# A graph kernel whose first norm, routing and last norm are rebuilt in chunks, with W_gc and W_res applied in the first norm

**Trace summary.** One profiled execution on the slowest core, in us unless ns is written; L12 is line 12 of the kernel. 1 busy time (PEld: TensorE's weight loads), 2 busy tenths in 40 slices (PEclk: granted clock), 3 DMA queues, 4 the chain that ended last, 5 costly groups with the idle time before them and its releaser, 6 DMA issues. The chain is left out here.

```text
span 7848.3 us, 92407 instructions
## 1 busy us (share of the span) xinstructions
PE 3708.6 (47%) x18826; PEld 2402.3 (31%) x18826; DVE 3800.0 (48%) x7089; ACT 2032.9 (26%) x3769; POOL 4371.0 (56%) x4046
## 2 busy tenths in 40 slices
PE   6111110777733333356655662445555570788910
PEld 3101100333300000044444441333333360677710
DVE  8000000888899999955555557322222242111127
ACT  0000000333399999711111110000000021222201
POOL 1777776677645555467777771777777504111141
PEclk9555555999966666677777775677767685999955
DMA  0000000333311010044555564533333501888831
GB/s 10 15 8 9 9 6 10 70 85 85 87 55 30 27 30 27 28 86 91 90 90 90 89 89 86 202 92 92 91 92 92 77 0 61 250 260 262 267 101 43
DMA packets 370907, 644.14 MB, mean 82 GB/s; under 512 B 102199, under 2 KB 234684, under 8 KB 370845
## 3 DMA queue, kind: packets, MB, share of 16 engines
q0 software_dynamic: 166464, 327.16, 20.9%
q1 hardware_dynamic: 197180, 284.34, 11.3%
q10 hardware_dynamic: 7200, 32.03, 1.0%
HBM read 506.89 MB, written 136.38 MB: 82 GB/s over the span
## 5 line engine op out<-in xcount | busy, mean ns | idle before, releaser
L108 POOL DMA_INDIRECT slots_by_target<-pay,target_slot x831 | 964.8, 1161 | 660.1 <-PE OE L889 426.8
L967 POOL DMA_INDIRECT rowsS<-hyperedge_rows,idxS x928 | 1041.1, 1122 | 404.6 <-issue 251.0
L1318 POOL DMA_INDIRECT rows<-h_table,idx x928 | 965.0, 1040 | 521.5 <-issue 263.5
L108 POOL DMA_INDIRECT slots_by_source<-pay,source_slot x831 | 865.0, 1041 | 452.6 <-issue 452.6
L1336 PE MATMUL pm<-rows,ohT 128*128 128x257 f32 x1856 | 683.2, 532 | 801.9 <-issue 536.6
L1336 PEld LDWEIGHTS pm<-rows,ohT 128*128 128x128 f32 x1856 | 471.4, 266 | 1013.7 <-issue 925.1
L889 PE MATMUL OE<-Pb,xs 128*32 128x512 f32 (+1 forms) x2352 | 410.9, 863 | 737.1 <-DVE xs L753 496.3
L592 PE MATMUL running<-onehot_edge,onehot_node 128*128 128x512 bf16 (+1 forms) x2784 | 573.1, 355 | 226.0 <-DVE onehot_edge L573 70.8
L1020 PE MATMUL pmS<-rowsS,ohS 128*128 128x256 f32 x1856 | 626.4, 497 | 54.0 <-DVE rowsS L1141 31.6
L734 DVE SCALAR_TENSOR_TENSOR Pb<-negative_b,ai,low 128x1251 f32<-128x1251 f32 x392 | 585.6, 1514 | 13.9 <-ACT low L820 13.9
L1352 DVE TENSOR_TENSOR ohT<-iota,edgesT 128x512 f32<-128x512 f32 x232 | 161.2, 696 | 840.6 <-issue 460.5
(11 more groups left out here) (307 smaller groups left out, 6093.5 us busy)
## 6 DMA issues: line engine op xcount, KB each, us to landing
w<-in_L_gnn_w_dram SPq DMA_DIRECT2D x322, 512.0 KB
negative_log_counts<-log_counts ACTq DMA_DIRECT2D x49, 625.5 KB
negative_log_counts<-no_edge POOLq DMA_DIRECT2D x49, 625.5 KB
log_counts_in<-negative_log_counts SPq DMA_DIRECT2D x49, 625.5 KB
expert_inputs<-zeroE SPq DMA_DIRECT2D x23, 896.0 KB
xt<-expert_inputs SPq DMA_DIRECT2D x161, 128.0 KB, 2.9
expert_outputs<-ye POOLq DMA_DIRECT2D x161, 128.0 KB, 3.7
rowsS<-hyperedge_rows,idxS POOLq DMA_INDIRECT x928
```

The lines of the kernel that those rows point to most:

```text
L108: self.pool.indirect_dma_start(self.table[:, :], bass.IndirectOffsetOnAxis(ap=self.slot[:, c:c + 1], axis=0), self.pay[:, c, :], None, bou ...
L967: pool.indirect_dma_start(rows[:, n % B, q, :], None, k.OEB[:, :], bass.IndirectOffsetOnAxis(ap=idx[:, n * Q + q:n * Q + q + 1], axis=0), ...
L1318: pool.indirect_dma_start(rows[:, n % B, q, 0:FEAT], None, k.H[:, :], bass.IndirectOffsetOnAxis(ap=idx[:, n * Q + q:n * Q + q + 1], axis=0 ...
```

**Starting point.**

| what | value |
|---|---|
| time, median of 3 runs (lowest to highest) | 7826.37 us (7823.47 to 7828.74) |
| the profiled execution's own time | 7850.15 us |
| its span in the trace | 7848.3 us |
| granted TensorE clock, mean over the span | 0.713 |
| busy, share of the span: TensorE matmul, VectorE, ScalarE, GpSimd | 47%, 48%, 26%, 56% |
| first norm: the multiply by rD starts, first gather issued | 4774.44, 4913.05 us |
| gather: last gather issued, last sums added from | 6237.26, 6258.58 us |
| dispatch: first and last scatter issued | 6542.86, 6678.70 us |
| combine: first gather issued | 7504.59 us |
| last norm: loads of gamma and beta issued from | 7680.09 us |

**Task.**

```python
x = _layernorm(x + hypergraph(x))
h = x * rsqrt(deg_out)[:, None]
m = segment_sum(h[src], dst) * rsqrt(deg_in)[:, None]
x3 = m @ W_gc + b_gc + (x @ W_res + b_res)
logits = x3 @ Wg + bg                     # top 2 of 64, softmax of the two
buf = zeros((E * CAP + 1, D)).at[slot].set(x3[tok])   # slot = expert * CAP + rank
core = sum of gate * (gelu(buf @ w1 + b1) @ w2 + b2)[slot]
y = x3 + core
y = (y - mean(y, 0)) * rsqrt(var(y, 0) + 1e-5) * gamma + beta
out = _layernorm(x + y)
```

**Patch.** The edges of `h_table`'s gather are linear in its rows, so W_gc is applied to the rows before they are gathered. The first norm now makes, chunk by chunk, the multiply by rD, the statistics (`bn_stats`, `bn_aggr`), the norm, two transposes per tile and both products; it writes `h_table` (x @ W_gc, scaled) and a new table `residual_rows` (x @ W_res + biases). The edges, their tile table and the zeros of `big2` are prepared there too, and the gather phase starts with the indirect DMAs. `expert_inputs` becomes 64 experts by 1024 slots plus one tile (67.1 MB filled with zeros in 64 DMAs, 49 of them released one by one by the sums), so a row's slot is known without the counts of the other experts. Routing adds the residual rows, makes logits, choice, rank and slot per chunk of 7 tiles, and scatters a chunk from `big2` as soon as its slots stand. Dispatch and combine are no phases of their own any more: the combine gathers (six buffers, indices straight from `gather_slot`) run within the last norm, whose column sums are made on TensorE tile by tile behind them.

```diff
-MT = ...; ZCOLS = 7 * FEAT
+SLOTS = EXPERTS * CAP; ZCOLS = 2048
 def phase_messages_back (end)
-            o(dve.tensor_tensor(k.big1[...], k.big1[...], k.rD[...] (broadcast), ALU.mult))
 def phase_first_norm
+        @block.gpsimd
+            pool.wait_ge(s_e, 32)
+            pool.tensor_copy(k.idxT[:, :], k.edgesT[:, :, 1]).then_inc(s_gi, 1)
+            pool.memset(k.big2[:, :, :], 0.0).then_inc(s_gi, 1)
+        @block.tensor
+            def turn(t):
...
+                for c in range(2):
+                    last = pe.transpose(pT[:, u, c * P:(c + 1) * P], k.big1[:, t, c * P:(c + 1) * P], k.ident[:, :])
+            def multiply(t):
...
+                pe.matmul(pX[:, u, 1, 0:FEAT], k.ones[0:2, :], bias[:, :], start=True, stop=False)
+                for m in range(2):
+                    for c in range(2):
+                        last = pe.matmul(pX[:, u, m, 0:FEAT], xT[:, u, c, :], Wc[:, c, m * FEAT:(m + 1) * FEAT],
+                                         start=(c == 0 and m == 0), stop=(c == 1))
+        @block.scalar    per tile: copy(t) of pT to xT, then
+                act.activation(hs[:, r % 2, c, :], pX[:, t % 2, 0, 0:FEAT], ACT.Copy, scale=dsq[:, t:t + 1]).then_inc(s_h, 1)
+                act.activation(rs[:, r % 2, c, :], pX[:, t % 2, 1, 0:FEAT], ACT.Copy).then_inc(s_r, 1)
+        @block.vector
+            def statistics(r):
+                o(dve.tensor_tensor(yh, yh, k.rD[...] (broadcast), ALU.mult))
+                o(dve.tensor_tensor(y, y, xc[:, r % 2, :, :], ALU.add))
+                for t in range(r * K, (r + 1) * K):
+                    last = dve.bn_stats(st[:, t, :], k.big1[:, t, :])
...
+            def normalise(r):
...
+                for t in range(r * K, (r + 1) * K):
+                    y = k.big1[:, t, :]
+                    dve.tensor_scalar(y, y, mv[:, t, 0:1], rstd[:, t:t + 1], ALU.subtract, ALU.mult).then_inc(s_n, 1)
 def phase_gather
-            for c in range(MT * FEAT // ZCOLS):
+            with sp.Fori(0, NTILE) as i:
+                sp.wait_ge(s_mm, i * (B * Q // 2) + 2)
+                sp.sem_inc(idle["sp"], 1)
+                sp.dma_start(flat[:, bass.ds(i * ZCOLS, ZCOLS)], zero[:, :]).then_inc(s_zf, 16)
+            for c in range(NTILE, SLOTS * FEAT // (P * ZCOLS)):
                 sp.dma_start(flat[:, c * ZCOLS:(c + 1) * ZCOLS], zero[:, :]).then_inc(s_zf, 16)
-            dve.tensor_copy(idx[:, :], edges[:, :, 1]).then_inc(s_idx, 1)
-            dve.memset(k.big2[:, :, :], 0.0).then_inc(s_m0, 1)
 def phase_route
+            for r in range(NR):                                   # GpSimd
+                pool.wait_ge(s_idx, r + 1)
+                for t in range(r * G, (r + 1) * G):
+                    for j in range(2):
+                        pool.indirect_dma_start(k.xbuf[:, :], bass.IndirectOffsetOnAxis(ap=sidx[:, t, j:j + 1], axis=0),
+                                                k.big2[:, t, 0:FEAT], None, bounds_check=bound,
+                                                oob_is_err=False).then_inc(s_sc, 16)
+            mix(0)                                                # VectorE
+            for r in range(NR):
+                if r + 1 < NR:
+                    mix(r + 1)          # x3 = m * din + residual rows, per tile
+                choose(r)               # 2 choices, T, running counts over 7 tiles
+                if r:
+                    place(r - 1)        # slot of each choice -> sidx
 def phase_experts
+                at = sp.value_load(tab[0:1, bass.ds(t + 2 * P, 1)], min_val=0, max_val=SLOTS // P)
-                sp.dma_start(xt[:, u, :], k.xbuf[bass.ds(t * P, P), :]).then_inc(s_lx[u], 16)
+                sp.dma_start(xt[:, u, :], k.xbuf[bass.ds(at * P, P), :]).then_inc(s_lx[u], 16)
 def phase_last_norm
+            for t in range(NTILE):                                # GpSimd
+                if t >= B:
+                    pool.wait_ge(s_add, 2 * (t - B + 1))
+                for j in range(2):
+                    pool.indirect_dma_start(rows[:, t % B, j, :], None, k.ybuf[:, :], ...)
...
+            pool.wait_ge(s_off, 1)
+            for r in range(NR):
+                x = k.big1[:, r * K:(r + 1) * K, :]
+                pool.tensor_tensor(x, x, offset[...] (broadcast), ALU.add).then_inc(s_xo, 1)
+                pe.matmul(pc[:, 1, 0:FEAT], w[:, :], k.big2[:, t, 0:FEAT], ...)     # TensorE, per tile
+                pe.matmul(pc[:, 2, 0:FEAT], w[:, :], sq[:, t % S, :], ...).then_inc(s_sum, 1)
+            def statistics(r):                                    # VectorE, once the column sums stand
+                o(dve.tensor_tensor(y, y, scale[...] (broadcast), ALU.mult))
+                dve.wait_ge(s_xo, r + 1)
+                o(dve.tensor_tensor(x, x, y, ALU.add))
+                ... bn_stats and bn_aggr per tile, then ScalarE's root and its final scale and shift per tile
-PHASES = [..., phase_gather, phase_route, phase_dispatch, phase_experts, phase_combine, phase_last_norm]
+PHASES = [..., phase_gather, phase_route, phase_experts, phase_last_norm]
```

More of the change, by code:

```diff
@@ L1238, in _ @@
+            act.wait_ge(s_dg, 1)
+            act.activation(dsq[:, :], dsq[:, :], ACT.Sqrt).then_inc(s_dq, 1)
+            root(0)
+            act.wait_ge(s_dq, 2)
+            for t in range(NTILE):
+                if t % K == 0 and t // K + 1 < NR:
+                    root(t // K + 1)
+                copy(t)
+                if t:
+                    scale(t - 1)
+            scale(NTILE - 1)
         @block.vector
@@ L1250, in _ @@
[L1250 to L1255, removed]
@@ new lines, in statistics @@
+                o(last)
+                for t in range(r * K, (r + 1) * K):
+                    last = dve.bn_aggr(mv[:, t, :], st[:, t, :])
+                o(last)
+                o(dve.tensor_scalar(rstd[:, sl], mv[:, sl, 1], EPS_LN, None, ALU.add))
+                dve.sem_inc(s_v, 1)
+            def normalise(r):
+                sl = slice(r * K, (r + 1) * K)
+                dve.wait_ge(s_sd, r + 1)
+                o(dve.reciprocal(rstd[:, sl], rstd[:, sl]))
+                for t in range(r * K, (r + 1) * K):
+                    y = k.big1[:, t, :]
+                    dve.tensor_scalar(y, y, mv[:, t, 0:1], rstd[:, t:t + 1], ALU.subtract, ALU.mult).then_inc(s_n, 1)
@@ L1323, in _, with sums @@
         def _(pe):
+            pe.wait_ge(s_m0, 1)
+            def sums(i, u):
+                n = i * B + u
+                pe.wait_ge(s_oh, n + 1)
+                pe.wait_ge(s_g[u], i * (16 * Q) + 16 * Q)
+                pe.sem_inc(idle["pe"], 1)
+                for q in range(Q):
+                    g = q // 2
+                    if q % 2 == 0:
+                        pe.wait_ge(s_add, n * (Q // 2) + g + 1)
+                        pe.sem_inc(idle["pe"], 1)
+                    last = pe.matmul(pm[:, (u % 2) * (Q // 2) + g, 0:FEAT + 1], oh[:, u, q, :], rows[:, u, q, :],
+                                     start=(q % 2 == 0), stop=(q % 2 == 1))
+                    if q % 2:
+                        last.then_inc(s_mm, 1)
             with pe.Fori(0, NI // B) as i:
                 for u in range(B):
[L1326 to L1339, removed]
+                    sums(i, u)
         @block.vector
@@ L1503, in transpose3, with logits @@
+            def logits(t):
+                r, i = t // G, t % G
                 pe.wait_ge(s_x3T, t + 1)
-                pe.sem_inc(idle["pe"], 1)
+                if i == 0 and r >= 2:
+                    pe.wait_ge(s_L, r - 1)
                 for c in range(2):
-                    last = pe.transpose(p3[:, u, c * P:(c + 1) * P], x3[:, u, c * P:(c + 1) * P], k.ident[:, :])
-                last.then_inc(s_tr3, 1)
-            def multiply(t, u):
-                pe.wait_ge(s_sT, t + 3)
-                pe.wait_ge(s_x3, t + 1)
-                pe.sem_inc(idle["pe"], 1)
-                for c in range(4):
-                    last = pe.matmul(pX[:, u, 0:FEAT], sT[:, u, c, :], Wc[:, c, :], start=(c == 0), stop=(c == 3))
-                last.then_inc(s_mm, 1)
@@ L1517, in logits @@
-            def logits(t, u):
-                pe.wait_ge(s_x3T, t + 3)
-                pe.wait_ge(s_L, t + 1)
-                pe.sem_inc(idle["pe"], 1)
-                for c in range(2):
-                    last = pe.matmul(pL[:, u, 0:E], x3T[:, u, c, :], Wg[:, c, :], start=(c == 0), stop=(c == 1))
-                last.then_inc(s_lg, 1)
-            def step(t, u, one, two, three):
-                if one:
-                    transpose(t + 2, u)
-                if three:
-                    transpose3(t, u)
-                if two:
-                    multiply(t + 1, 1 - u)
-                if three:
-                    logits(t, u)
@@ L1534, in _, with ranks @@
-            skewed(pe, step)
-            pe.wait_ge(s_A, 1)
-            for r in range(NTILE // G):
-                rhs = T[:, r * G:(r + 1) * G, :].rearrange("p i e -> p (i e)")
```

(118 more changed lines are left out.)

667 lines of the change are left out of this document (319 added, 348 removed).

**Predicted.** Four stages behind the hypergraph part follow one another, so each counts in full: first norm +47, gather +10, routing and dispatch -250, combine and last norm -119, in sum -312 us, giving 7514 us; range 7450 to 7575 us, faster 0.96.

**Effect.** The edit saved 3.0% of the run time.

| | before | after |
|---|---|---|
| time, median (lowest to highest), same chip | 7834.1 us (7823.47 to 7860.21), 8 runs | 7599.77 us (7578.0 to 7617.83), 8 runs |
| ratio, 95% interval | | 0.9698 [0.9679, 0.9717] |
| profiled execution, its span | 7850.15, 7848.3 us | 7607.69, 7605.9 us |
| granted TensorE clock, mean | 0.713 | 0.727 |

The kernel became 3.0% faster, as forecast in direction. The forecast of 7514 us was 86 us too low, and its range ended at 7575. Of the 86 us, 78 are a change smaller than forecast (234 us between the medians, not 312); the other 8 are the kernel before, which took 7834.1 us beside the changed one and 7826.37 us in the three runs that the forecast started from.

The account below looks back on a forecast made before the run.

Parts of the forecast that it names:

- First norm, +47 forecast: First norm: TensorE sets the pace, 2.9 us per tile, 141 us for 49 tiles; about 185 us instead of 139.
- Gather, +10 forecast: Gather stage: the fill grows from 21.1 to 67.1 MB, most of the new fill spread out; 10 us more.
- The rival: Gather held by its transfers: tripled fill slows each of 928 gathers by 0.4 us, 371 us, ending near 7875; slower 0.03.
- The forecast's own 10 us: Gather: matmul records, 99 in the burst's 87 us against 429 in 300 us, were read as TensorE lagging about 10 us.
- Routing and dispatch, -250 forecast: Last sums to last scatter: 420 us becomes 170, scatters starting once two chunks are chosen, about 40 us in.
- 98 scatters at 1.27 us plus some contention, about 130 us: Routing's scatters beside later choices: 98 at 1.27 us each plus some contention from the busy VectorE, about 130 us in all.
- Combine and last norm, -119 forecast: Final 344 us becomes 225: gathers' idle part falls from 74.9 to some 30 us, column sums hidden, chunked end 95 us.
- The column sums hide under the gathers: Last norm: column sums run hidden under the combine gathers, which are busy for 99.3 us and idle for some 30.
- 95 forecast: Chunked end of the last norm: 95 us, not free of VectorE waits behind GpSimd's large add.
- Experts, 0 forecast: Expert stage: the experts stay as they were, no change in time.

**Why the prediction was right in direction and 86 us too optimistic.**

**The main cause of the gain.** Routing and dispatch fell from 418.2 to 200.6 us, nine tenths of the 242 us between the two profiles. With the scatters held until all slots stood, and nothing else changed, they took 271.2 us. So 71 us of the 218 come from scattering a chunk while later ones are chosen. The other 147 come from a shorter path, nearly all of it in front of the scatters: 282.4 us before, of which TensorE worked for some 160 and the choice over all rows took the other 120, and 141.7 with the scatters held. Two things shorten it, the products with W_gc and W_res moved to the first norm and the choice made chunk by chunk beside the logits; no run separates them, and the first norm is 46 us longer for the products. The second part of the gain is the combine run inside the last norm, from 343.7 to 258.0 us.

**First norm, +47 forecast, +46 measured: right.** TensorE is busy for 48.98 of 50 us there and sets the pace. The estimate took its matmul durations from a stretch at the granted clock 1.00, and the new stage ran at 0.90 to 1.00 from about 4800 us on, in all five profiles with both products. The forecast gave no reason for that clock, so this part is luck: with the W_res product left out, TensorE was busy for 50.00 of 50 us but stayed at 0.50, and the stage took 211.8 us, longer with less work.

**Gather, +10 forecast, +5 measured: right.** The rival (fill traffic slows each of 928 gathers by 0.4 us, 371 us in all) did not happen. With the fill cut from 67.1 to 22 MB the gather took 1326.1 us against 1327.9. The stage ran at 137 GB/s where it had run at 91, and kept its 1.42 us per gather. The forecast's own 10 us don't follow from its rows: 99 matmul records in 87 us, against 429 in 300, are a lag of 17 to 18 us, and the kernel before had that lag as well.

**Routing and dispatch, -250 forecast, -218 measured: mechanism right, size off by 32 us.** The step that failed is "98 scatters at 1.27 us plus some contention, about 130 us". They took 154.4 us. Held until all slots stood, they took 129.5 us, so 25 us are the price of running them beside the choices. 20 of these are one wait: from 6368 to 6400, beside the scatters, TensorE made about one tile's logits in 7 to 13 us, at the granted clock 0.50 from 6369 on. VectorE stood idle for 20 us for them, the slots came late, and GpSimd then waited 19.9 us for slots. The other 5 are the scatters themselves, busy for 106.2 us instead of 100.6; the kernel before needed 95.2, so the forecast's "some contention", 5 to 6 us, turned out as 11. More than half of the 11 is two scatters that took 4.10 and 4.06 us instead of 0.97, in the GpSimd timeline after:

```profile
6461.36 4.10 POOL L1576 DMA_INDIRECT expert_inputs<-big,scatter_slot  x1 [0.30 <-issue]
...
6468.32 4.06 POOL L1576 DMA_INDIRECT expert_inputs<-big,scatter_slot  x1 [0.30 <-issue]
```

Each began 0.2 us after a VectorE operation with two inputs in SBUF over 3136 elements (the second such operation at 6468.11):

```profile
6461.19 3.43 DVE L1740 TENSOR_TENSOR A<-A,e 128x3136 f32<-128x3136 f32 x1
```

The page "SBUF — State Buffer" of the Trainium skill, "Who interferes with whom", says that a VectorE instruction with two SBUF inputs contends with a GpSimd instruction that reads SBUF; the trace agrees, with 3.1 us lost per collision. The operation between the two, a reduction over as many elements with one input, had two scatters beside it that took 0.97 us each. With the scatters held, two of them met the same operations and took 3.28 and 4.06 us, so these collisions are no part of the 25 us. Of the other 7 us of the miss, 6 are the start: 46.2 us before the first scatter, not 40.

**Combine and last norm, -119 forecast, -86 measured: here a step was wrong.** "The column sums hide under the gathers" is the step that failed: the gathers ended 134.4 us after they began (130 forecast) and the end took 93.9 us (95 forecast), but 29.7 us came between. For 20.45 of them VectorE stood idle for the column sums; the other 9 are the last rows' landing and adding, for which the forecast had no term. The sums are two matmuls per tile, far less than a tile's 2.7 us of gathers. Yet from about 7392 to the last gather TensorE stood at the granted clock 0.50 and advanced one tile per 11.2 us at most, then did 27 tiles in the 29 us behind the last gather. Giving the squares 49 buffers left a wait of 26.1 us, and putting the sums in a hardware loop 27.8 us, where the variants with this part untouched had 27.3 to 31.0. So neither the buffers nor TensorE's written-out code are the cause.

Nor is it the low clock beside the gathers. These are windows of the kernel after (length; busy us and count of TensorE's matmuls, its weight loads, VectorE, ScalarE, GpSimd; granted clock, DMA share, GB/s). At 1.00 beside the gathers TensorE made 33 matmul records in 10 us and at 0.50 later four, but earlier, at 0.50 beside the same gathers, it worked with hardly a gap and made 12 in 5 us. And the slowing begins ahead of the low clock: the gaps open from 7386, at 1.00, and the clock falls at about 7392:

```profile
7373.00:7378.00 5.00, 4.91 (x12) 3.93 (x13) 4.15 (x9) 2.17 (x6) 4.00 (x4) 0.50 0.28 79
7380.00:7390.00 10.00, 7.47 (x33) 5.57 (x31) 5.40 (x12) 1.77 (x5) 7.66 (x8) 1.00 0.36 103
7386.00:7392.00 6.00, 1.48 (x6) 0.68 (x4) 3.33 (x8) 0.42 (x1) 4.64 (x5) 1.00 0.34 96
7390.00:7400.00 10.00, 2.07 (x4) 1.17 (x4) 5.58 (x12) 0.42 (x1) 7.78 (x8) 0.62 0.34 98
7430.00:7440.00 10.00, 2.08 (x4) 1.18 (x4) 3.77 (x8) 0.42 (x1) 7.80 (x8) 0.50 0.36 105
```

In the kernel with the scatters of routing held, TensorE still kept up with the gathers 55 to 65 us behind the first of them, at 0.50, with 14 records in 10 us:

```profile
7473.00:7483.00 10.00, 7.44 (x14) 3.97 (x14) 5.05 (x12) 1.25 (x3) 7.77 (x8) 0.50 0.35 98
```

The slowing sets in some 40 to 70 us behind the first gather, in all six profiles of the changed design. It is not TensorE's alone: with 49 buffers VectorE's tiles came 4.20 us apart, three steps of 1.40, while TensorE's came 11.2 us apart, eight steps of 1.40, and the clock in question is TensorE's. In the norm without the W_res product TensorE ran at 0.50 for 150 us, with no GpSimd work beside it, and made 113 records in 50 us, over 22 in each 10 us. In the gather stage, where code and work are others, stretches at 0.50 beside indirect DMAs show eight and nine records in 10 us. What the slow stretches of routing and of the last norm have in common is a stream of GpSimd's indirect DMAs that has run for a while; with its end the slowing ends. What of it holds the engines was not found: the slow supply of instructions to several engines is a rival that no run excludes.

**Experts, 0 forecast, +27 measured: mostly open.** Kernels with the same matrix work took 803.6 to 863.3 us here in six profiles of the changed design and 806.6 and 813.9 us in two of the kernel before. The variant with the old compact layout, which fills and reads the expert inputs as before, had the longest. The stage moves the same bytes each time, 263 GB/s over the 803.6 us and 245 GB/s over the 863.3 us, while TensorE's busy time hardly moved (706 and 715 us): its own work is not what grew, and what did was not found. So most of the 27 us can be a difference between executions. That the middle of the six (832.8 us) lies 23 us over the mean of the two is not explained.

**The sum.** Forecast -312, between the profiles -242. The 70 us are 32 (routing and dispatch, mostly scatters beside choices) + 33 (last norm, mostly column sums not hidden) + 27 (experts) - 5 (gather) - 1 (norm) - 18 (ahead of the change, where a second profile of the kernel before ended at 4762.7 us, with no change made), and 2 of rounding and of the step between dispatch and experts. The range was too narrow because it allowed for no term that would fail altogether, and for no spread between executions in an 800 us stage.

**What to carry to other kernels.**

Don't write down small TensorE work under a stream of GpSimd's indirect DMAs as hidden because its own time is short: here two matmuls per tile, under 1 us at clock 1.00 and 1.7 us at 0.50, kept pace with the gathers for some 40 us and then took 11.2 us per tile. Read such a stretch in windows of 5 to 10 us before you name a cause: the pair of a low clock and gathers fits the slow windows and is refuted by the ones just ahead of them. When two stages are overlapped, price each at its length beside the other (161.7 and 154.4 us) and not alone (141.7 and 129.5 us), and leave a large VectorE operation with two SBUF inputs out of the stretch in which GpSimd scatters. A long stage that the change doesn't touch still belongs in the range, with its spread from one execution to the next.

**What the runs showed of the hardware that was not expected.**

- TensorE, busy without a gap for 150 us with two transposes, the bias product and two products of 256 columns per tile, stayed at the granted clock 0.50 (1.2 GHz); with two more such products it stood at 0.90 to 1.00 from about 4800 us on and finished the same 49 tiles 27 us sooner.
- Some 40 to 70 us into a stream of GpSimd's indirect gathers (28 us into the scatters), TensorE slowed to eight instructions per 11.2 us, with no wait that the profile names ("issue"), in written-out code and in a loop alike: in even steps of 1.40 us with 49 buffers of squares, in bursts with 4 or 7. VectorE fell from 2.6 to 4.20 us per tile in the same stretch of the run with 49 buffers. Earlier in the stream TensorE kept pace, at clock 0.50 too. In the 29 us behind the last gather it was busy for 27.8 us.
- Zero fill of 67.1 MB beside 928 indirect gathers cost them nothing measurable (1327.9 against 1326.1 us with 22 MB).
- A VectorE add over 1792 elements took 5.68 us beside GpSimd's add of the same size and 2.02 us once that had ended, and the chunked end with all its pieces still took 93.9 us.
